# Three attention stages of a decoder: bf16 mask rows, their own banks and norms for group 0, and the scores of pair i+2 in front of the turn of pair i

### What is the reference?

```
# 16 heads of 8 columns, scale = 8 ** -0.5, n = layernorm(x), one softmax over 64 keys
# self0 (layer 0): q, k, v from n, causal
# cross0 (layer 0): q from n, k and v from ctx; q and k are rotated (rope) after their biases
# cross1 (layer 1): q = n, k = v = ctx, no projections; scores get (mask - 1) * 10000
p = softmax(scale * q @ k.T + bias)
x = x + (p @ v) @ W_out + b_out
```

### Which lines change?

The diff does six things. (1) TensorE issues the scores of pair i+2 just before the turn of pair i, instead of the scores of pair i+1 at the head of the iteration, and VectorE treats pair i+1 (`front`) in the iteration of pair i. (2) The mask of cross1 is split once, on GpSimd during self0, into three bf16 parts that add up to it; cross1 loads them into three rows of a bf16 tile, six small transfers for a group, and the mask matmul has bf16 operands. (3) Group 0 has banks of its own for its projections and values. (4) The norm of group 0 of cross0 and of cross1 is made and turned in the stage before (self0, and the decay attention). (5) The context is turned inside self0, one group in each group, and the stage `turn_context` is gone. (6) Three waits for weights that were loaded long before are added in the expert part of layer 1.

```diff
+            if 0 <= k < NG and (step != "next" or g == NEXT):
                 order[step, k] = len(order)
     for step in ("ot", "y"):
...
-SELF = {"before": ["turn", "k", "q"], "slots": ["turn", "k", "q", "v0", "v1", "ot", "y"]}
-ROPE = {"before": ["k", "kr", "turn", "q", "qr"], "slots": ["k", "kr", "turn", "q", "qr", "v0", "v1", "ot", "y"]}
-PLAIN = {"before": ["turn"], "slots": ["turn", "v0", "v1", "ot", "y"]}
-
-
-def softmax_attention(nc, title, e, kind, W, mask=None):
+NEXT = 6
+SELF = {"banks": {"k": 0, "q": 1, "v1": 6}, "before": ["turn", "k", "q"], "slots": ["turn", "k", "q", "v0", "v1", "ot", "y", "ctx", "next"]}
+ROPE = {"banks": {"k": 0, "kr": 1, "q": 2, "qr": 3, "v1": 6}, "before": ["k", "kr", "q", "qr"], "slots": ["k", "kr", "turn", "q", "qr", "v0", "v1", "ot", "y"]}
+PLAIN = {"banks": {"v1": 6}, "before": [], "slots": ["turn", "v0", "v1", "ot", "y"]}
...
     rope = kind is ROPE
+    ready = 0 if kind is SELF else 1
+    at = lambda step, g: e.bank(kind["banks"].get(step, 7) if g == 0 else 7)
...
-            kmr = room.pair(GT)
+            q_b, k = q, e.CT
+            q = xnT = lambda g: e.firstT if g < ready else q_b(g)
+            km_all = room.take(GT).bitcast(BF16)
+            kmr = lambda g: km_all[:, (g % 2) * GT:(g % 2 + 1) * GT]
...
+            xnT = lambda g: e.firstT if g < ready else xnT_b
...
         ln = PipedNorm(e, s, room, e.X, lambda g: xn, 1e-5, dstT=xnT, bank=e.bank(7))
+        ln.skip = ln.unscaled = ready
+        nxt = AheadNorm(e) if kind is SELF else None
...
             @block.sync
             def _(sp):
+                sp.wait_ge(s["m_zero"], 1)
                 for g in range(NG):
                     if g >= 2:
                         sp.wait_ge(s["s_mm"], NT * (g - 1))
-                    sp.dma_start(kmr(g), mask[g * NB:(g + 1) * NB, :].rearrange("b k -> (b k)").partition_broadcast(P)
-                                 ).then_inc(s[("m_in0", "m_in1")[g % 2]], 16)
+                    for h in range(2):
+                        for i in range(3):
+                            sp.dma_start(kmr(g)[h * S + i:h * S + i + 1, :],
+                                         e.mask_parts[g * NB:(g + 1) * NB, i * S:(i + 1) * S]
+                                         ).then_inc(s[("m_in0", "m_in1")[g % 2]], 16)
 
         @block.tensor
         def _(pe):
...
+                if rope and step == "v1" and g == 0:
+                    pe.wait_ge(s["b_cp"], 1)
+                elif use[step, g] >= 1 and not (g == 0 and (ready or step in kind["banks"]) and step in kind["before"] + ["v0", "v1"]):
                     pe.wait_ge(s["misc_cp"], use[step, g])
-                return e.bank(7)
+                return at(step, g)
...
                     project("qr", g, W("Wq_rot"), xnT(g))
+
+            def context(g):
+                bank7("ctx", g)
+                if g == 0:
+                    pe.wait_ge(e.late["ctx"], 16 * NG)
+                transpose_group(pe, e, e.bank(7), e.ctx_in[:, g * GT:(g + 1) * GT]).then_inc(s["misc_mm"], 1)
+
+            def turn_next():
+                bank7("next", NEXT)
+                pe.wait_ge(s["nx_xn"], NT)
+                transpose_group(pe, e, e.bank(7), e.firstN).then_inc(s["misc_mm"], 1)
 
             def scores(i):
...
                     else:
-                        pe.wait_ge(s["misc_cp"], use["turn" if kind is PLAIN else "q", g] + 1)
-                        if kind is PLAIN:
-                            pe.wait_ge(s["m_done"], g + 1)
+                        if kind is SELF or g >= ready:
+                            pe.wait_ge(s["misc_cp"], use["turn" if kind is PLAIN else "q", g] + 1)
                 tile = lambda b2, h: tiles(sbank(i)[b2 * S:(b2 + 1) * S, h * 512:(h + 1) * 512], HH)
...
                         ins = pe.matmul(tile(b2, h), q(g)[rows, t:t + S], kbd(i)[rows, :, b2 * S:(b2 + 1) * S],
                                         start=True, stop=rope)
+                if j == 0 and kind is PLAIN:
+                    pe.wait_ge(s[("m_in0", "m_in1")[g % 2]], 96 * (g // 2 + 1))
                 for b2 in range(2):
...
                                             start=False, stop=True)
                         if kind is PLAIN:
-                            ins = pe.matmul(tile(b2, h), e.first[rows, :], repeat(kmr(g)[rows, t:t + S], HH),
+                            ins = pe.matmul(tile(b2, h), e.three[rows, :], repeat(kmr(g)[rows, t:t + S], HH),
                                             start=False, stop=True)
                 ins.then_inc(s["s_mm"], 1)
 
...
                 turn(0)
                 keys(0)
             queries(0)
             queries_rot(0)
+            if not rope:
+                scores(0)
             values("v0", 0)
             values("v1", 0)
             if rope:
-                pe.wait_ge(s["b_cp"], 1)
-            scores(0)
+                scores(0)
+            scores(1)
             for i in range(n):
                 g, j = i // NT, i % NT
-                if i + 1 < n:
-                    scores(i + 1)
                 if j == 0:
                     keys(g + 1) if rope else turn(g + 1)
                 if j == 1:
                     output(g - 1)
                 if i >= 1:
                     heads(i - 1)
+                if j == 3 and kind is SELF:
+                    context(g)
                 if j == 0:
                     if rope:
                         keys_rot(g + 1) if g + 1 < NG else None
                         values("v0", g + 1)
                 if j == 2:
                     values("v1", g + 1) if rope else turn_out(g - 1)
+                if i + 2 < n:
+                    scores(i + 2)
                 turn_p(i)
+                if i == NT * NEXT + 3 and kind is SELF:
+                    turn_next()
                 if j == 0 and rope:
...
                     copy("ot", g - 1, oT)
+                if j == 3 and kind is SELF:
+                    copy("ctx", g, e.CT(g))
                 copy_p(i)
+                if i == NT * NEXT + 3 and kind is SELF:
+                    copy("next", NEXT, e.firstT)
...
+            def mask_parts():
+                own = Chain(p_, s["m_own"])
+                part = lambda i: e.mask_parts[:, i * S:(i + 1) * S]
+                p_.wait_ge(e.late["mask"], 16)
+                own.step(p_.tensor_scalar(e.mask_rest, e.mask_rest, -1.0, 10000.0 * float(HD) ** 0.5, ALU.add, ALU.mult))
+                for i in range(2):
+                    own.step(p_.tensor_copy(part(i), e.mask_rest))
+                    own.step(p_.tensor_tensor(e.mask_rest, e.mask_rest, part(i), ALU.subtract))
+                own.step(p_.tensor_copy(part(2), e.mask_rest))
+
+            if not ready:
+                normed(0)
             if rope:
                 rotated(0, k(0), 0)
+            blocks(0)
+            if rope:
                 rotated(0, q(0), 1)
-            masks(0)
-            blocks(0)
...
                     biased(g)
+                if kind is SELF and i == NT * (NEXT - 3):
+                    mask_parts()
+                if kind is SELF and i == NT * (NEXT - 2):
+                    nxt.rstd(p_, s, 0, 0, 1e-5)
+                if kind is SELF and i == NT * (NEXT - 1):
+                    p_.wait_ge(s["ah_rstd"], 1)
+                    nxt.scale(p_, s["nx_xn"], 0, e.firstN, nxt.rs(0))
...
+                stats(0)
             rotate("k", 0, 0)
             rotate("kr", 0, 1)
             rotate("q", 0, 0)
             rotate("qr", 0, 1)
-            take_values("v0", 0)
-            take_values("v1", 0)
+            if kind is PLAIN:
+                v.memset(km_all, 0.0).then_inc(s["m_zero"], 1)
+            if rope:
+                take_values("v0", 0)
+                take_values("v1", 0)
+            front(0)
+            if not rope:
+                take_values("v0", 0)
+                take_values("v1", 0)
             stats(1)
             for i in range(n):
                 g, j = i // NT, i % NT
                 if i >= 2:
                     back(i - 2)
-                front(i)
+                if i + 1 < n:
+                    front(i + 1)
                 if j == 0:
...
 
...
+                if c == 4:
                     pe.wait_ge(s["v_done"], k + 2)
-                    ln.turn(pe, g + 1)
+                    if g + 1 < NG:
+                        ln.turn(pe, g + 1)
+                    else:
+                        pe.wait_ge(s["nx_xn"], NT)
+                        transpose_group(pe, e, e.bank(3), e.firstN).then_inc(s["nx_tr"], 1)
...
-                    ln.copy(a, g + 1)
+                if c == 5:
+                    if g + 1 < NG:
+                        ln.copy(a, g + 1)
+                    else:
+                        a.wait_ge(s["nx_tr"], 1)
+                        a.activation(e.firstT, e.bank(3), ACT.Copy).then_inc(s["nx_xT"], 1)
...
+            ahead.rstd(q, s, 0, 0, 1e-5)
+            q.wait_ge(s["ah_rstd"], 1)
```

(57 more changed lines are left out.)

33 lines of the change are left out of this document (14 added, 19 removed).

### What does the profiler show before the change?

The page is one execution under the profiler, slowest core; times in us unless marked ns, Lnnn a source line. Parts: engine busy times, 40 slices in busy tenths (PEclk is TensorE's granted clock), DMA queues, the critical chain, the costliest instruction groups (busy, mean ns, idle before and its releaser), DMA issues. The chain is left out here.

```text
span 3086.5 us, 73053 instructions
## 1 busy us (share of the span) xinstructions
PE 2630.4 (85%) x28145; PEld 1848.2 (60%) x28145; DVE 1935.9 (63%) x4362; ACT 1305.9 (42%) x2205; POOL 1444.3 (47%) x1591
## 2 busy tenths in 40 slices
PE   7988849999999979886788888687787999899895
PEld 4655538987777746655233333254456888788784
DVE  4757771137676657543499999945665667776533
ACT  3533344431111134322566566343343666666553
POOL 5636732233122056154488888754473123322655
PEclk9989969999999989799799999997887999999998
DMA  9200005630000010035122222100000000000575
GB/s 331 93 1 2 1 8 166 173 101 3 3 3 2 3 57 15 1 94 170 49 66 69 70 72 65 52 1 1 5 2 8 6 8 20 12 9 26 164 217 153
DMA packets 116936, 177.68 MB, mean 58 GB/s; under 512 B 33264, under 2 KB 78576, under 8 KB 115952
## 3 DMA queue, kind: packets, MB, share of 16 engines
q1 hardware_dynamic: 101648, 156.46, 16.7%
q0 software_dynamic: 7168, 14.78, 1.4%
q10 hardware_dynamic: 7776, 1.77, 0.3%
HBM read 150.53 MB, written 38.40 MB: 61 GB/s over the span
## 5 line engine op out<-in xcount | busy, mean ns | idle before, releaser
L3214 POOL TENSOR_TENSOR arena<-arena 128x512 f32<-128x512 f32 x256 | 321.1, 1272 | 64.2 <-DVE arena L3306 55.4
L680 POOL TENSOR_SCALAR arena<-arena 128x4 f32<-128x4 f32 x95 | 21.9, 230 | 693.3 <-DVE arena L672 654.4
L3306 DVE TENSOR_TENSOR_SCAN arena<-ps,arena 128x512 f32<-128x512 f32 x256 | 312.9, 1222 | 31.0 <-ACT ps L3149 28.5
L2996 PE MATMUL ps<-arena,const_w 128*128 128x512 f32 x512 | 274.5, 621 | 16.3 <-DVE arena L3314 15.2
L163 PEld LDWEIGHTS ps<-L_attn_w,arena 128*128 128x128 f32 x1920 | 233.6, 194 | 51.9 <-issue 34.5
L163 PE MATMUL ps<-L_attn_w,arena 128*128 128x128 f32 x1920 | 251.9, 282 | 9.2 <-ACT arena L3079 4.7
L3149 ACT ACTIVATE ps<-arena,aneg 128x504 f32<-128x504 f32 x256 | 166.6, 677 | 62.4 <-DVE arena L3306 61.7
L2041 ACT ACTIVATE arena<-ps,L_attn_w 128x512 f32<-128x512 f32 x64 | 44.0, 687 | 331.6 <-PE ps L1975 331.6
L3314 DVE TENSOR_TENSOR arena<-arena,ps 128x512 f32<-128x512 f32 x256 | 170.8, 667 | 0.0
L436 ACT ACTIVATE arena<-ps 128x1024 f32<-128x1024 f32 x96 | 98.4, 1025 | 150.7 <-PE ps L338 150.7
L163 PE MATMUL ps<-L_attn_w,ct_all 128*128 128x128 f32 x1024 | 138.7, 287 | 24.8 <-DVE arena L2708 11.6
(11 more groups left out here) (585 smaller groups left out, 6461.8 us busy)
## 6 DMA issues: line engine op xcount, KB each, us to landing
arena<-b_rows SPq DMA_DIRECT2D x128, 256.0 KB, 3.1
arena<-zone_w SPq DMA_DIRECT2D x54, 512.0 KB, 3.6
pair_in<-pair_free SPq DMA_DIRECT2D x1, 17680.0 KB, 77.3
ct_all<-pair_w SPq DMA_DIRECT2D x30, 578.0 KB
arena<-rt SPq DMA_DIRECT2D x24, 384.0 KB, 3.3
arena<-pair_w SPq DMA_DIRECT2D x10, 578.0 KB
arena<-pair_in SPq DMA_DIRECT2D x40, 130.0 KB
arena<-ctx SPq DMA_DIRECT2D x16, 256.0 KB, 4.1
```

Source lines behind the costliest of these rows:

```text
L2996: pe.matmul(acc(c), e.ident, hc(m, c), start=(k == 0), stop=(k == N - 1)).then_inc(s["acc_mm"], 1)
L3214: q.tensor_tensor(bu(m, c), du(g, c), bs(m), ALU.mult).then_inc(s["bu_done"], 1)
L3306: v.tensor_tensor_scan(hs(m, c), at(2 * m + c), bu(m, c), 0.0, ALU.mult, ALU.add).then_inc(s["hs_done"], 1)
```

### What were the times without the change?

| what | value |
|---|---|
| time, median of three runs | 3084.35 us |
| profiled execution, its own time | 3088.41 us |
| profiled execution, span | 3086.5 us |
| TensorE (PE) busy | 2630.4 us, 85% of the span |
| VectorE (DVE) busy | 1935.9 us, 63% |
| GpSimd (POOL) busy | 1444.3 us, 47% |
| ScalarE (ACT) busy | 1305.9 us, 42% |
| mean granted TensorE clock | 0.928 of full speed |

### What was predicted before the run?

The prediction took TensorE to bound all three attentions. It summed mask 20, exponential waits 12, other waits -4, starts 22 and context -4 to 46 us saved, forecasting 3038 us, range 3010 to 3064 us.

### Did it help?

The kernel now needs 1.4% more time.

The changed kernel takes 3127.57 us (median of four runs, 3126.32 to 3132.04), the kernel before in the same comparison 3086.7 us. The ratio is 1.014, with a 95% interval of 1.0112 to 1.0169: the change makes the kernel slower by some 41 us.

The account below looks back on a forecast made before the run.

Parts of the forecast that it names:

- The step that failed: Cross0 and cross1 loops: moved scores fill TensorE's exponential waits (9.4 and 4.6 us), counted 12 us, less 4 us for other waits.
- 32 pairs times 0.64 us is 20 us: Cross1's mask matmuls on TensorE: a pair takes 1.04 us, 0.40 us in bf16, saving 20 us over 32 pairs.
- Own banks and a ready norm should save 7 us there, about 10 us in cross1 ... and 5 us in self0: Starts of cross0 ("there"), cross1 and self0: shorter chains before each loop, 22 us in the sum.
- ... so this term is about -4 us: Context turn: some 9 us stage goes; transposes (5 us) and about 1 us bank wait per group return in self0.
- The stages behind keep their order and their time: Stages behind the changed ones: claimed unchanged in order and time, with no term in the sum.
- The way to a slower kernel: Before the turn, TensorE waits for subtraction and late GpSimd keys, 1 us in 96 pairs: 3135 us; chance of slower 0.03.

### Why was the prediction wrong?

**The outcome.** I forecast 3038 us and a gain of 46 us. The kernel became 41 us slower (3127.57 us). The main cause is the new order of the pairs. With both engines put back in the old order and the rest of the change kept, the kernel took 3061.1 us, 66.5 us less; the new order alone, put into the kernel before, cost 71 us (3157.2 us).

**The step that failed** is "The new place of the scores fills TensorE's wait for the exponential ... so I count 12 us for both loops together less 4 us lost". The first half of it is true: TensorE waited 21.1 us, in 21 places, for the exponential ahead of turns before, and in the changed kernel one weight load of a turn is left that waits for it, for 1.2 us. I asked only what the scores would fill at their new place, and never what they had been filling at the old one. And I put all other waits that would grow at 4 us: the term stood in my sum as a gain of 8 us and was a loss of 66.5 us. I had also weighed VectorE by cross1, where it is busy for 107.1 of 146 us before the change; in cross0's loop it is busy for 129.0 of 170 us, and there its new order cost most. Two things followed, of nearly equal size.

- *TensorE, 31.5 us.* At the head of an iteration the scores stood behind the turn of one pair and the last step of a group, and in front of the next step and of the heads, which read ScalarE's copies of those results. The 1.0 us of scores (1.3 to 1.9 us with their bias) ran while ScalarE copied for 1.0 us or 0.6 us. Now turn and heads stand back to back, and the copy and the way there and back lie open: in the changed kernel the heads wait 14.1 us for it in 28 pairs of cross1, and in cross0 two projections (one behind the turned norm, one behind the turned output) wait 8.5 and 7.0 us for theirs. With only TensorE's order new the kernel took 3092.6 us, against 3061.1 us with both orders old. In 28 pairs of each of the three loops TensorE's new order, alone, did away with 18.3 us of waits for the exponential, as I forecast, and put 42.0 us of waits for copies where there had been 0.8 us. So the traces show these waits to be new with that order; no run took them away alone. The one that tried, with the heads moved behind the scores, took 3192.0 us, as other waits grew.
- *VectorE, 35.0 us.* One pair ahead, its subtraction writes the score tile that TensorE is just about to turn, since there are two. So VectorE sat idle for 135.8 us ahead of its maximum until a turn ended, and then spent 2.4 us on maximum and subtraction before it came to the instruction that empties bank 7, for which TensorE stood waiting. With VectorE alone back in its old order the kernel took 3092.6 us; with its new order and a third score tile it took 3094.4 us. So it is this wait, and not the place of maximum and subtraction in the order, that costs. Two buffers carry one pair in flight and not two.

**What idle time added.** In cross0 TensorE's busy time grew by 9.3 us for the same work, and the granted clock over its loop fell from 0.97 to 0.92. At 322.5 us of the changed kernel, behind a wait of 1.07 us for bank 7, two matmuls of a projection took 2.01 us where the same shape took 1.02 us at 319.0 us; the granted clock of 322 to 325 us is 0.60. With VectorE's order undone the clock of cross0's loop is 0.97 again and TensorE is busy for 146.4 us, as before; with the third score tile and no other change it is 0.97 too, at 147.4 us. In self0 the same happens in places: at 121.5 us, behind a wait of 1.02 us, the scores of a pair took 1.99 us where they take 1.09 us elsewhere, and the granted clock of 121 to 124 us is 0.54, which is near the 1.2 GHz level. But over self0's loop the third tile did not raise the clock (0.96 without it, 0.94 with it), so fewer waits did not bring a higher clock everywhere. The Trainium skill, in "TensorE: Matmul & The Clock Gate", section "What's actually happening", says that the clock knows only two levels, 1.2 and 2.4 GHz, and that activity keeps it at the higher; the two durations of the scores, 1.99 and 1.09 us, agree.

**"32 pairs times 0.64 us is 20 us"** (the mask in bf16) was right for TensorE and too large for the clock on the wall. With the old order TensorE is busy for 18.2 us less in 28 pairs of cross1 (138.7 to 120.5 us), which is 0.65 us a pair; the stretch is 14.1 us shorter (147.9 to 133.8 us), as TensorE's idle time in it rose from 9.3 to 13.2 us. In the changed kernel the gain is all eaten by the order (147.6 us).

**"Own banks and a ready norm should save 7 us there, about 10 us in cross1 ... and 5 us in self0"** was right for cross0 and wrong for cross1. From the exponential of self0's pair 28 to the first of cross0 it took 52.2 us before and 35.9 us with the old order and the new banks: 16.3 us, where I had 7 us and 9 us for the stage that went. Self0's first exponential comes 2.2 us sooner, not 5. Cross1's start gained nothing: 24.6 us before, 26.3 us in the run with the old order, from VectorE's last addition of the stage before to the first exponential. The keys are there after 4 us and the first scores after 6 us, and then TensorE waits for the mask. In the changed kernel:

```profile
1125.17 0.34 SPq L4254 DMA_DIRECT2D L_attn_w<-L_xattn  x1
...
1126.61 8.65 SPq L250 DMA_DIRECT2D arena<-mask_parts  x12
1127.89 0.21 PEld L345 LDWEIGHTS ps<-arena,first_t 64*64 64x64 f32 x8 [4.52 <-POOL arena L531]
...
1136.60 0.64 PE L357 MATMUL ps<-arena,three 64*64 64x512 bf16 x4 [6.90 <-DMA arena<-mask_parts]
```

The mask's transfers are issued behind the load of 3204 KB of weights for a later stage, which takes 10.4 us to land, and the DMA engines are busy to 0.95 and more from 1128 to 1134 us. The old mask load landed 10 us after the start too (GpSimd waited for it until 1096.0 us), but the norm and the turn hid it. Behind the mask stand, in VectorE's order, the statistics of group 1, and behind their turn, in ScalarE's order, the first exponential. The chain lost its first link and was held by the second. The Trainium skill, in "DMA: Bandwidth & Descriptors", section "Rules for kernel authors", advises to join many small transfers into one large one. The trace bears out the price in issue, 12 issues in 8.65 us. But the first six, which are all that the first scores wait for, are out after about half of that, and the wait lasts until 1136.6 us, about when the large load has landed (1125.2 + 10.4 us). So I put it down to the load in front; no run moved the one or the other.

**"... so this term is about -4 us"** (the context turned inside self0) was too pessimistic: with the old order 28 pairs of self0 take 147.1 us after 143.5 us, 3.6 us more and not the 13 us of my transposes and waits in 32 pairs. The transposes show in TensorE's busy time (3.4 us more), but the wait for bank 7 that I charged comes only with VectorE's new order (6.1 us in the changed kernel, no such row without it). All told, what is not order saves 24.8 us; I had 38 us for it. "The stages behind keep their order and their time" did not quite hold either: in the profiled runs, from the exponential of cross0's pair 28 to the first of cross1 it took 714.2 us before and 719.8 us with the old order, of which cross1's start explains 1.7 us; the rest was not followed up.

**The way to a slower kernel** that I named had nearly the right time, 3135 us, by luck, as its cause was the wrong one. It had TensorE waiting for GpSimd's keys and for the subtraction, ahead of the scores. In the changed kernel the scores wait 2.5 us for keys in cross0's loop and 1.4 us in cross1's. That way exists: with the scores of pair i+2 at the head of the iteration they wait 47.1 us for keys in 190 us of cross0, and the kernel takes 3208.5 us.

**What stays open.** The 31.5 us of TensorE's order are measured, but their split between heads, projections and the rest is read from the trace. In 28 pairs each of self0, cross0 and cross1 they are 8.7, 4.6 and 10.4 us. In the profiled executions the two kernels lie 28.2 us apart, so some 4.5 us are left for the ends of the stages and the stages between; they were not followed up. The split into 35.0 and 31.5 us holds for taking VectorE's order back first; the other way round it was not measured.

### What carries over to other kernels?

Before an instruction block is moved to fill a wait, write down what it covers where it stands: on an engine that keeps program order, whatever lies between a producer and the reader of its copy is hiding a round trip. Before an engine is set to run one more pair ahead, count the buffers of each tile that it writes; with one too few (here the score tile) the engine that runs ahead waits for the last reader, and all that stands behind it waits as well. When a start-up chain is cut at one link, look up when the next link (here a transfer behind a large load) is due before counting the gain.

### What did the runs show that I had not expected?

A third score tile takes away none of VectorE's work and moves its start by about 1.0 us a pair, the length of a turn, and this gives back 33.2 us: the time of a single bank that is passed from engine to engine depends on where each of them is in its order, not on how busy it is (VectorE is at 62% of the span). The granted clock over cross0's loop fell from 0.97 to 0.92 with no wait longer than 2.5 us in it, and 9.3 us of the 28.8 us that cross0's 28 pairs lost are TensorE doing the same work longer.
